# Attention and a mixture of experts on one core: weights laid out contiguously, and the second unit of row maxima issued one score matmul earlier

**Trace summary.** How to read it: one execution, slowest core, us unless ns; L and a number is a source line. 1 busy time by engine, 2 the same in 40 slices (tenths; PEclk the granted TensorE clock), 3 DMA queues, 4 the chain that set the end, 5 groups by cost and what they waited for, 6 DMA issues and landing times. The chain is left out here.

```text
span 1701.6 us, 25757 instructions
## 1 busy us (share of the span) xinstructions
PE 1411.0 (83%) x9452; PEld 693.1 (41%) x9452; DVE 1163.1 (68%) x1734; ACT 970.3 (57%) x2014; POOL 524.8 (31%) x712
## 2 busy tenths in 40 slices
PE   3399989889997988889998899989999998510997
PEld 1144544444443443333333333333333333110997
DVE  3467767776776678678887788868888884030665
ACT  0045765665565665567776677766777777400443
POOL 4124233524345351412022230311200130045567
PEclk9569999999998998889999999999999999855999
DMA  2331322212313121333131311212112000149331
GB/s 74 94 81 63 96 69 66 89 65 77 119 60 90 57 87 48 90 111 134 50 131 49 101 55 39 77 40 76 51 39 65 28 39 14 53 135 301 103 92 42
DMA packets 64152, 133.95 MB, mean 79 GB/s; under 512 B 8779, under 2 KB 39886, under 8 KB 59648
## 3 DMA queue, kind: packets, MB, share of 16 engines
q1 hardware_dynamic: 60704, 123.95, 23.7%
q0 software_dynamic: 3328, 8.41, 1.4%
HBM read 80.28 MB, written 59.28 MB: 82 GB/s over the span
## 5 line engine op out<-in xcount | busy, mean ns | idle before, releaser
L765 DVE TENSOR_REDUCE NM<-slot 128x2 f32<-128x1024 f32 (+2 forms) x896 | 955.0, 1106 | 276.4 <-PE slot L540 171.7
L732 ACT ACTIVATE PT<-stb 128x512 f32<-128x512 f32 x1664 | 861.7, 583 | 437.1 <-PE stb L642 433.0
L642 PE MATMUL stb<-QALL,KALL 64*128 64x512 f32 (+3 forms) x1792 | 595.7, 434 | 10.8 <-ACT PT L732 8.8
L540 PE MATMUL slot<-KALL,QALL 62*128 62x512 f32 (+3 forms) x1792 | 478.9, 453 | 102.3 <-DVE NM L765 71.0
L615 PE MATMUL OB<-PT,VG 128*32 128x512 f32 (+3 forms) x3584 | 447.3, 579 | 12.7 <-POOL PT L916 12.6
L642 PEld LDWEIGHTS stb<-QALL,KALL 64*128 64x128 f32 x1792 | 288.7, 193 | 329.9 <-ACT PT L732 247.1
L540 PEld LDWEIGHTS slot<-KALL,QALL 62*128 62x128 f32 x1792 | 212.3, 194 | 297.9 <-DVE NM L765 172.8
L877 POOL TENSOR_SCALAR NMP<-NM 128x16 fp32r<-128x16 f32 x64 | 13.0, 203 | 535.5 <-DVE NM L773 388.5
L916 POOL TENSOR_SCALAR_AFFINE_SELECT PT<-PT 128x512 f32<-128x512 f32 x128 | 79.5, 635 | 206.4 <-ACT PT L732 206.0
L615 PEld LDWEIGHTS OB<-PT,VG 128*32 128x32 f32 x3584 | 75.6, 110 | 140.3 <-issue 116.4
L547 PE MATMUL slot<-MASKS,IDB 64*128 64x128 bf16 (+1 forms) x1024 | 88.8, 220 | 0.0
(11 more groups left out here) (107 smaller groups left out, 931.6 us busy)
## 6 DMA issues: line engine op xcount, KB each, us to landing
KALL<-k_scratch SPq DMA_DIRECT2D x64, 256.0 KB
QALL<-q_scratch SPq DMA_DIRECT2D x128, 128.0 KB
heads_scratch<-OT SPq DMA_DIRECT2D x32, 512.0 KB, 2.9
q_scratch<-parts SPq DMA_DIRECT2D x32, 256.0 KB
sorted_scratch<-in_no_token SPq DMA_DIRECT2D x8, 962.5 KB
XS<-sorted_scratch SPq DMA_DIRECT2D x40, 192.5 KB, 2.5
k_scratch<-parts SPq DMA_DIRECT2D x14, 512.0 KB
NUM<-heads_scratch SPq DMA_DIRECT2D x8, 512.0 KB, 5.2
```

The costliest lines, as they stand in the source:

```text
L540: last = nc.tensor.matmul(slot(it)[:, HALF * s:HALF * s + keys], QALL[lo:lo + MROW, g, qt // 4, pp, qt % 4 * P:(qt % 4 + 1) * P], KALL[lo: ...
L642: last = nc.tensor.matmul(o[:, col:col + HALF - off], KALL[lo:lo + KROWS, g, pp, kt * P:(kt + 1) * P], QALL[lo:lo + KROWS, g, half, pp, of ...
L732: nc.scalar.activation(PT[:, n % 2, j, 0:width_of(pieces)], stb[:, m % 3, 0:width_of(pieces)], ACT.Exp, scale=SCALE).then_inc(exp_done[n % ...
L765: emptied(nc.vector.tensor_reduce(NM[:, half, c // HALF, at::8], slot(it)[:].rearrange("p (s k) -> p s k", s=2)[:, :, 0:keys], AX.X, ALU.m ...
```

**Timings so far.**

| | before |
|---|---|
| time, median of 3 runs | 1711.59 us (1709.83 to 1712.92) |
| the profiled execution: its time, its span | 1703.45 us, 1701.6 us |
| busy over the span: PE, PEld, DVE, ACT, POOL | 83%, 41%, 68%, 57%, 31% |
| mean granted TensorE clock | 0.922 of full speed |
| prologue until the first units of maxima | 0 to 66.25 us |
| attention until the last output chunk is copied | to about 1470 us |
| end of attention, routing, staging of rows and weights | about 1470 to 1573 us |
| the 40 tiles of the experts | 1573 us to the end |
| layernorm of the prologue on POOL, eight instructions (L950) | 6.23 us, from 21.27 us |
| the same operation on DVE, mean of one, 128x128 (L1166, after 1600 us) | 342 ns |
| idle of DVE before its maxima (L765), ended by PE | 276.4 us in all, 171.7 of it by slot L540 |
| idle of PE before the units of maxima (L540), ended by DVE | 102.3 us in all, 71.0 of it by NM L765 |

**Task.**

```python
x = L0_attn_x                                         # (4, 1024, 128)
x = x + _layernorm(attn(_layernorm(x), ...))          # causal, 16 heads of 8 channels
x = x + _layernorm(ffn(_layernorm(x), ...))

def ffn(x):                                           # B, S, H = 4, 1024, 128; NH, E, F = 16, 8, 512
    hn = _layernorm(x, ln1_g, ln1_b)
    q, k, v = heads(hn @ wq + bq), heads(hn @ wk + bk), heads(hn @ wv + bv)
    attn = softmax(einsum('bhqd,bhkd->bhqk', q, k) / sqrt(D))      # not causal
    x = x + (merge(attn @ v) @ wo + bo)
    hn2 = _layernorm(x, ln2_g, ln2_b).reshape(-1, h)
    idx = argmax(hn2 @ gate_w + gate_b, axis=-1)      # one of 8 experts for each token
    mid = relu(einsum('th,ehf->etf', hn2, w1) + b1[:, None, :])
    y = einsum('etf,efh->eth', mid, w2) + b2[:, None, :]
    return x + y[idx, arange(tokens)].reshape(b, s, h)
```

**Change tried.** Three things are altered. (1) The experts' weights: a block of the hidden layer is now 128 neighbouring features instead of every fourth one, so the stationary operand is read from `WS` without a stride, and the rows of `w2` are laid out to match. The biases `b1` come in by one load in the prologue, a transpose on TensorE and a copy on ScalarE, instead of eight loads in the staging; the constants `BF` and `IDS` are loaded in the prologue too. (2) The first layernorm (0, "n1") and the last (N_IT - 1, "moe") move from GpSimd to VectorE. (3) The second slotted item of each step is issued behind the second score matmul instead of the third.

```diff
--- before.py
+++ after.py
@@ -239,6 +239,10 @@
         pos8 = sb("pos8", [P, NT, 8], U32)
         pos8f = sb("pos8f", [P, NT, 8])
         OHB = sb("OHB", [P, NT, E])
+        B1R = sb("B1R", [E * F // P, P])
+        B1T = sb("B1T", [P, E * F // P])
+        BF = sb("BF", [P, 2, P])
+        IDS = sb("IDS", [P, B * NT], U32)
         OH = sb("OH", [P, B, NT * E])
         BQ1, BQS, BK1, BKS, BQ2, BK2, G1, B1, G2, B2 = range(10)
 
@@ -248,6 +252,7 @@
         s_tokens = [sem(f"s_tokens{b}") for b in range(B)]
         s_before, s_sorted, w_in, counted, placed = (
             sem(n) for n in ("s_before", "s_sorted", "w_in", "counted", "placed"))
+        b1_in, b1_turned, b1_done = sem("b1_in"), sem("b1_turned"), sem("b1_done")
         s_cleared = sem("s_cleared")
 
 
@@ -334,6 +339,9 @@
                 sp.wait_ge(s_rows, 2)
                 for dst, src in row_fills:
                     sp.dma_start(dst, src).then_inc(s_fill, 16)
+                sp.dma_start(B1R[:], b1.rearrange("e (f p) -> (e f) p", p=P)).then_inc(b1_in, 16)
+                sp.dma_start(BF[:], before).then_inc(s_before, 16)
+                sp.dma_start(IDS[:], token_ids).then_inc(s_before, 16)
                 sp.wait_ge(s_load, 16 * len(loads))
 
             @block.vector
@@ -344,6 +352,17 @@
                 dve.wait_ge(s_late, 16 * len(late_loads))
                 nc.vector.tensor_copy(KRR[:], KRB[:]).then_inc(s_rows, 1)
                 nc.vector.tensor_copy(IDB2[:], IDF2[:]).then_inc(s_init, 1)
+
+            @block.tensor
+            def _(pe):
+                pe.wait_ge(s_load, 16 * len(loads))
+                pe.wait_ge(b1_in, 16)
+                nc.tensor.transpose(slots[0][:, 0:E * F // P], B1R[:], idf[0:E * F // P, 0:E * F // P]).then_inc(b1_turned, 1)
+
+            @block.scalar
+            def _(act):
+                act.wait_ge(b1_turned, 1)
+                nc.scalar.copy(B1T[:], slots[0][:, 0:E * F // P]).then_inc(b1_done, 1)
 
             @block.gpsimd
             def _(pool):
@@ -645,7 +664,7 @@
                         last.then_inc(st_full[n % 2], 1)
                         if at == 0 and mine:
                             item(mine[0])
-                        if at == 2 and mine[1:]:
+                        if at == 1 and mine[1:]:
                             item(mine[1])
                     if before is not None:
                         weigh(before, n - 1)
@@ -815,6 +834,13 @@
                         for t in range(NT):
                             last = nc.vector.bn_aggr(mv[:, t, :], st6[:, t, :])
                         last.then_inc(stats_done, 1)
+                    elif kind == "norm" and it[1:] in ((0, "n1"), (N_IT - 1, "moe")):
+                        which = it[2]
+                        dve.wait_ge(rstd_done, norms[it[1:]] + 1)
+                        for t in range(NT):
+                            last = nc.vector.tensor_scalar(norm_dst[which][:, t, :], norm_src[which][:, t, :],
+                                                           mv[:, t, 0:1], rstd[:, t:t + 1], ALU.subtract, ALU.mult)
+                        last.then_inc(norm_done, 1)
                     elif layer == 1 and kind == "side" and it[2] in ("q", "k", "qs", "ks"):
                         name = it[2]
                         wait_slot_full(dve, it)
@@ -937,7 +963,7 @@
                         pool.wait_ge(stats_done, norms[it[1:]] + 1)
                         link(nc.gpsimd.tensor_scalar(rstd[:, 0:NT], mv[:, 0:NT, 1], EPS, None, ALU.add))
                         nc.gpsimd.tensor_tensor(rstd[:, 0:NT], rstd[:, 0:NT], halfneg[:], ALU.pow).then_inc(rstd_done, 1)
-                    elif kind == "norm":
+                    elif kind == "norm" and it[1:] not in ((0, "n1"), (N_IT - 1, "moe")):
                         which = it[2]
                         pool.wait_ge(rstd_done, norms[it[1:]] + 1)
                         if which == "n1" and 0 < i <= B:
@@ -976,8 +1002,6 @@
         WIDE = F + F + C + NF
         W = sb("W", [P, E, WIDE], F32, moe)
         WS = sb("WS", [P, DEEP, WIDE], F32, moe)
-        BF = sb("BF", [P, 2, P], F32, moe)
-        IDS = sb("IDS", [P, B * NT], U32, moe)
         TOK = sb("TOK", [P, B * NT, ROW], F32, moe)
         ones = sb("ones", [P, B * NT], F32, moe)
         cnt = sb("cnt", [P, B * NT, E], F32, moe)
@@ -997,16 +1021,13 @@
         pR = moe.enter_context(nc.psum_tensor("pR", [P, 2, HALF], F32))
 
         w_loads = [(W[:, :, 0:F], w1.rearrange("e c f -> c e f"))]
-        w_loads += [(W[:, e, F:2 * F].rearrange("p (f c) -> p f c", f=NF), w2[e].rearrange("(p f) c -> p f c", f=NF))
+        w_loads += [(W[:, e, F:2 * F].rearrange("p (f c) -> p f c", f=NF), w2[e].rearrange("(f p) c -> p f c", f=NF))
                     for e in range(E)]
         w_loads += [(W[:, :, 2 * F:2 * F + C], b2.unsqueeze(0).to_broadcast([P, E, C]))]
-        w_loads += [(W[:, e, 2 * F + C:WIDE], b1[e].rearrange("(p f) -> p f", f=NF)) for e in range(E)]
 
         with nc.Block() as block:
             @block.sync
             def _(sp):
-                sp.dma_start(BF[:], before).then_inc(s_before, 16)
-                sp.dma_start(IDS[:], token_ids).then_inc(s_before, 16)
                 for b in range(B):
                     for n, src in enumerate((hn_d, xa_d, x1_d)):
                         sp.dma_start(TOK[:, b * NT:(b + 1) * NT, n * C:(n + 1) * C], src[b])\
@@ -1014,6 +1035,7 @@
                 for dst, src in w_loads:
                     sp.dma_start(dst, src).then_inc(w_in, 16)
                 sp.wait_ge(w_in, 16 * len(w_loads))
+                sp.wait_ge(b1_done, 2)
 
             @block.tensor
             def _(pe):
@@ -1021,6 +1043,10 @@
                 for n in range(2):
                     nc.tensor.matmul(pR[:, n, 0:B * NT * E], BF[:, n, :], OH[:].rearrange("p b te -> p (b te)"),
                                      start=True, stop=True).then_inc(counted, 1)
+
+            @block.scalar
+            def _(act):
+                nc.scalar.copy(W[:, :, 2 * F + C:WIDE], B1T[:].rearrange("p (e f) -> p e f", f=F // P)).then_inc(b1_done, 1)
 
             @block.vector
             def _(dve):
@@ -1253,8 +1279,7 @@
                         pe.wait_ge(h_done, i * PER + u - 1)
                     for f in range(NF):
 
-                        w_f = WS[:, u % DEEP, 0:F].rearrange("c (p f) -> c f p", f=NF)[:, f, :]
-                        last = nc.tensor.matmul(pH[:, u % 2, f * P:(f + 1) * P], w_f, XTS[:, u % 2, :],
+                        last = nc.tensor.matmul(pH[:, u % 2, f * P:(f + 1) * P], WS[:, u % DEEP, f * P:(f + 1) * P], XTS[:, u % 2, :],
                                                 start=True, stop=True)
                     last.then_inc(h_full, 1)
```

**Forecast.** TensorE sets the expert stage's pace, then the loop of VectorE and GpSimd at about 2.55 us a tile. Savings of 11 + 4 + 5 + 1.5 = 21.5 us, attention 0, give 1690 us, range 1673 to 1704.

**Outcome.** The edit saved 0.86% of the run time.

The changed kernel takes 1697.9 us, the median of six runs (1692.9 to 1702.5), against 1712.4 us before (1709.8 to 1715.3): ratio 0.9914, 95% interval 0.9890 to 0.9938, 14.5 us less. A second set on another occasion gave 0.9896 (0.9869 to 0.9923). The profiled executions took 1703.45 us (span 1701.6) before and 1692.89 us (span 1691.2) after. That of before was 9 us quicker than its kernel's median, so the two traces show 10.4 us of difference.

A forecast was written before the change was run, and what follows sets the result against it.

The forecast's parts named there:

- Hidden passes cost what back passes cost: Expert stage, TensorE: read contiguously, the hidden matmuls (1.86 us a tile) would cost what the back ones do, 0.89 us.
- TensorE would be relieved to 1.9 us a tile, but VectorE and GpSimd would hold it at 2.55 us: Expert stage: the loop of VectorE and GpSimd becomes the next bound, 0.3 us less a tile, 11 us in all.
- Only steady tiles were counted: Expert stage: the saving of 0.3 us a tile was taken for some 36 tiles, 11 us.
- The last layernorm, 4 us: Ahead of the expert stage: 6.24 us on GpSimd become about 2.5 us for eight VectorE instructions, 4 us less.
- The staging, 5 us: Staging: small bias loads end it at 1573, some 5 us late; without them and with early count inputs, 5 us less.
- The prologue, 1.5 us of gain: Prologue: the norm gives back 4 us, the new transpose holds the first barrier some 2.5 us; 1.5 us less.
- The second unit of maxima, 0 us with 8 either way: Attention: issued one score matmul earlier, it may delay ScalarE or feed VectorE 0.2 us sooner; counted 0, 8 us either way.
- The feared case: Attention: blocked maxima hold up ScalarE 0.1 us in some 400 steps, 40 us, ending at 1730 us; slower overall 0.08.

**Why the prediction was right in sign and range, and too large in size.**

The forecast was 1690 us, 21.5 us less; measured were 1697.9 us and 14.5 us less (17 us in a second set). Most of it comes from two places that the forecast named. **The hidden layer's weights without a stride** shorten the stage of 40 tiles from 128.6 to 121.0 us: with nothing but the stride put back, the stage took 127.9 us and the kernel 7.4 us more. **The last layernorm on VectorE** accounts for most of the 4.6 us by which the end of the attention shrinks. The total is nearer than its terms deserve, which is luck: three terms of the sum missed by 8.6 us together, and about 4 us came back from the order of the maxima, which the forecast had counted as 0.

- **Hidden passes cost what back passes cost: right.** Weight loads of 128x128 float32 with a step of four elements took 327 ns and went to 200 ns; those of the back layer took 194 ns before and 201 after. The eight passes of a tile went from 1.86 to 0.89 us. The Trainium skill, page "SBUF — State Buffer", section "The DMA port swizzle", says that each access which crosses to a new 16-byte line pays a penalty. A step of four float32 does so at every element, and the trace agrees: 0.233 us for a pass with the step, 0.111 us without. The same passage puts the stride that is free at 4 fp32; if that means a step of four elements, the trace differs, since this step doubled the pass, and the measurement decides.
- **TensorE would be relieved to 1.9 us a tile, but VectorE and GpSimd would hold it at 2.55 us: the bound was named rightly, the term was mis-sized.** It was 2.73 us, and the stage gave 7.7 us instead of 11. The estimate comes to the old tile of 2.87 us less the 0.28 us that VectorE waited there for TensorE. It left out GpSimd's own account: in those same tiles GpSimd already had under 0.04 us idle (add 0.33 us, power stretched to 1.17, scatter of the rows 1.03, 0.31 between). After the change it is full again. In steady tiles the power no longer meets VectorE's copy of the weights; the add ahead of it does, is held to 0.82 us instead of 0.2, and with the power (0.57), the scatter (1.03) and 0.31 us between they make 2.73. In the last three tiles, where no weights are copied any more, the same instructions repeat every 2.11 us. In four tiles in a row in which the power still met the copy (1.00 to 1.17 us), GpSimd's round went from 2.76 down to 2.55 us, the figure of the forecast; from the next tile on the add met the copy and the round was 2.73. With the power left out the kernel took 1664.7 us against 1694.7, a tile 1.85 to 1.90 us and the stage 93.8 us, which shows that GpSimd's round, and neither TensorE nor the loads of rows, ate the rest of the gain. The Trainium skill, page "SBUF — State Buffer", section "SBUF: two separate sides", calls the port pair that VectorE and GpSimd share "an **exclusive lock**, not a bandwidth split", which goes for the whole instruction to the one that starts first. The trace agrees with the full block: the add of 0.2 us ends 0.04 us behind the copy of 0.74 us. It doesn't show the first part: the add is recorded as starting 0.04 us ahead of the copy, and it is the add that is held.
- **Only steady tiles were counted.** The step from 2.87 to 2.73 us is worth 5 us over 36 tiles; the other 2.7 us are mostly the first four tiles, which ran at 1.9 to 2.5 us until GpSimd had fallen behind. The seam at the end of each round of ten tiles is dearer than before (starts of the weight copy 3.9 to 4.7 us apart, before 3.0 to 3.9), but a few quick tiles follow it, and the two about cancel.
- **The last layernorm, 4 us: right.** Eight instructions took 6.24 us on GpSimd and 2.14 us on VectorE, 4.1 us less on a path on which everything waits; the stage shrank by 4.6 us. No run put this part back alone; the number is the trace's. The stage took 30.8 to 31.6 us in all six profiles with this layernorm on VectorE, and 35.6 and 35.7 us in the two with it on GpSimd.
- **The staging, 5 us: too large, it gave 2.7 us, and for another reason.** The step that failed is that the small bias loads ended the staging at 1573 us. They had landed by 1571.5 us, but GpSimd ended last: its last scatter landed at 1569.2 us, then a DRAIN of its sequencer took 2.7 us, and the barrier of all engines let the first load of sorted rows go at 1573.0 us. In all eight profiles this load comes 3.7 to 3.8 us after the landing of the last scatter, with the bias loads or without. After the change the last scatter landed at 1566.5 us and the load went at 1570.2 us. Of the 2.7 us, 1.4 are that the scatters began earlier, since the count's inputs are there already. The other 1.3 are a shorter way from the last scatter's issue to its landing (4.25 us against 5.54); with the old bias loads it was 4.4 us in another profile, so they aren't shown to be the cause.
- **The prologue, 1.5 us of gain: wrong in sign, it lost 1.5 us.** The layernorm did shrink from 6.23 to 2.14 us. The first barrier was put 2.5 us later, but came 5.9 us later: its bias load was issued at 15.5 us, behind the fills of the key rows, and landed 5.9 us after that, so it alone took more than the 2.5 us that the prediction gave to the whole detour. With this load behind the three first ones of the queue the first statistics started at 20.0 us instead of 22.6, and two further small loads, whose issue takes 1.8 and 1.9 us, held the rest.
- **The second unit of maxima, 0 us with 8 either way: the size held, the balance of it was a gain.** Issued one score matmul earlier in the kernel before, with nothing else changed, it gave 1705.3 against 1711.4 us, ratio 0.9975 (0.9956 to 0.9993), about 4 us; put back late in the changed kernel it gave 1698.6 against 1694.7, with intervals that overlap. The feared case, that blocked units hold up ScalarE in 400 steps for 40 us, didn't come. TensorE's matmuls did wait longer for slots (86.8 against 71.0 us), and all its idle time in the attention rose by 18 us, from 132.6 to 150.7; but ScalarE waited for scores only 3 us longer in all (436.0 against 433.0), and TensorE's busy time for the same 8688 matmuls fell by 15 us. What gain the profiles show sits in the second attention layer, 786.2 to 791.2 us in six with the unit early, 791.9 and 796.4 us in two with it late. Why it gains, whether by VectorE being fed sooner or by TensorE's granted clock, which is 0.97 against 0.95 and 0.94 of full speed from 680 to 930 us, stays open: no run tells the two apart.
- **What two profiles alone would have said.** Side by side they show the attention 3 us slower, as the one of before was of an unusually quick execution: its first attention layer took 611.0 us, 4 to 14 us less than in the seven others. Times of many runs turned that around.

Added up, 7.7, 4.6 and 2.7 us less and 1.5 us more make 13.5 us, and the order's 4 us bring it to 17.5. Measured were 14.5 us (10.6 to 18.8 by the interval) and, in the second set, 17.2 us.

**What to carry to other kernels.**

Before crediting a faster engine with its whole saving, write the loop of the other engines out instruction by instruction at the new phase: which instruction of GpSimd will now meet which copy of VectorE. A small operation that is hidden can become the bound; here one power on 128 numbers, 0.57 us long, costs 0.85 us a tile, 27 us over the stage, where the weights without a stride gave 7.7 us. Add up each engine's own instructions as well: an engine without idle time is a bound, whatever another engine waits for. And work moved ahead of a barrier isn't free: here the issue and landing of three small loads cost the prologue 5.9 us, more than the 4.1 us that the faster layernorm had won. Before a late transfer is blamed for a barrier, look for what each engine does last ahead of it; here it was GpSimd's scatters and its DRAIN.

**What was not expected of the hardware.**

- GpSimd's add on 128x1 took 0.2 us alone and 0.82 to 0.83 us beside VectorE's 0.74 us copy. VectorE's copy wasn't stretched in those tiles. In one tile it started while GpSimd was in the issue of an indirect DMA, and took 1.01 us instead of 0.74 us. With the power left out the copy met the issue of the scatter instead, and that issue took 1.2 to 1.37 us instead of 0.99.
- GpSimd's DRAIN at the end of the block with the indirect DMAs took 2.66 to 2.67 us in all eight profiles, after the last of them had landed.
- The issue of a small DMA took 0.4 us at the head of the queue in the prologue, and 1.77 to 1.91 us for the first two behind the fills of the key rows; the third behind them took 0.64 us. The Trainium skill, page "SBUF — State Buffer", section "The DMA setup-cost knee", gives every transfer a roughly fixed 2 us. The load of the token ids in the staging of the kernel before agrees with 1.8 us; the bias load took 5.9 us from issue to landing in the changed kernel and 7.4 us among the first loads of the prologue, and there the measured numbers decide.
